# Order of masks and projections, the engine that forms x2, the layout of the last norm, and the place of the constants in an eight-core transformer layer

## What was changed

Seven things are altered. (1) In the attention VectorE masks before it evicts projections, and the cost table that spreads the fills is made from the columns that ScalarE exponentiates; six fills go ahead of the first scores. (2) GpSimd does both operations of x2, and the buffers of x2 no longer rotate; the weight loads of the ring are placed between those operations. (3) The first statistics are left out behind the first rest job and then caught up two at a time. (4) The second half's last norm is done with tokens on partitions: TensorE transposes the residual against an identity, and ScalarE and VectorE evict with scale and bias per token. (5) Its sums over the first 15 feature tiles are copied and turned by one-row matmuls ahead of the last tile. (6) The constants are fetched behind the inputs, not ahead of them. (7) The second half goes to an output tensor of its own, `yt`, with tokens as rows.

```diff
-        cost.append(sum(0.1 + 0.9 * (512 - first_col(h, kt + a)) / 512 for a in range(2))
-                    + (1.2 if 2 * d + 1 == LAST[gi] else 0.0))
+        cols = [512 - first_col(h, kt + a) for a in range(2)]
+        matmuls = 0.35 + sum(0.00125 * c for c in cols)
+        exps = sum(0.165 + 0.00167 * c for c in cols) + (0.6 if kt < 4 else 0.0)
+        cost.append(0.45 + max(0.0, exps - matmuls))
...
+    x2s = [[at(f"x2s0_{m}", (202 + m if m < 2 else 4 * ((m - 2) // 3) + 1 + (m - 2) % 3) * KB, 512, BF16) for m in range(16)],
+           [at(f"x2s1_{m}", (84 + m if m < 12 else 52 + m) * KB, 512, BF16) for m in range(16)]]
...
-        t.wait_ge(pre, 32)
...
+        t.wait_ge(pre, 32)
+        t.wait_ge(ve_k, 5)
         for k in range(16):
             job(0, k)
+        t.wait_ge(ve_k, 8)
         t.wait_ge(sc_v, 8)
         t.wait_ge(gp_ones, 2)
+        for j, k in FILLS[0][:6]:
+            job(j, k)
         for d in range(NS // 2 + 1):
             if d < NS // 2:
                 scores(2 * d)
                 scores(2 * d + 1)
-                for j, k in FILLS[d]:
+                for j, k in FILLS[d][0 if d else 6:]:
...
-                while next_b < JOBS[j][1]:
-                    behind(0, next_b)
-                    next_b += 1
+                for b in range(2):
+                    if j != REST[0][0] and next_b < JOBS[j][1]:
+                        behind(0, next_b)
+                        next_b += 1
...
+        def by_token(q):
+            if q < 4:
+                t.wait_ge(ve_var, 1)
+            elif q == 5:
+                t.wait_ge(ve_r2, 32)
+            elif q >= 6:
+                if q % 2 == 0:
+                    t.wait_ge(sc_yk, q // 2 - 2)
+                else:
+                    t.wait_ge(ve_yk, q // 2 - 2)
+            for a in range(4):
+                i = t.matmul(pK[q % 6][:, 128 * a:128 * a + 128],
+                             res3[1][:, 4 * (q // 4) + a, 128 * (q % 4):128 * (q % 4) + 128], ident[:, :],
+                             start=True, stop=True)
+            i.then_inc(pe_k, 1)
...
+        t.wait_ge(id_in, 16)
+        t.wait_ge(gp_one, 1)
+        t.wait_ge(sc_row, 2)
+        for b in range(4):
+            t.matmul(pSum[1][:, b:b + 1], sum_row[0:1, 128 * b:128 * b + 128], one_f[0:1, 0:1],
+                     start=(b == 0), stop=False)
+        t.wait_ge(ve_r2, 32)
+        for b in range(4):
+            t.matmul(pSum[1][:, b:b + 1], res3[1][:, 15, 128 * b:128 * b + 128], ones128[:, 0:1],
+                         start=False, stop=(b == 3))
+        for b in range(4):
+            t.matmul(pSq[1][:, b:b + 1], sq_row[0:1, 128 * b:128 * b + 128], one_f[0:1, 0:1],
+                     start=(b == 0), stop=False)
+        t.wait_ge(sc_sq2, 32)
+        for b in range(4):
+            i = t.matmul(pSq[1][:, b:b + 1], sq_t[1][:, 128 * b:128 * b + 128], ones128[:, 0:1],
+                         start=False, stop=(b == 3))
+        i.then_inc(pe_row, 1)
+        for q in range(6):
+            by_token(q)
...
-                s.wait_ge(ve_x2, 16)
+                s.wait_ge(gp_x2, 16)
+            else:
+                s.wait_ge(x2_out[0], 256)
...
+            if d == 30:
+                s.wait_ge(pe_st2, 31)
+                s.copy(out=sum_row[0:1, :], in_=pSum[1][0:1, :]).then_inc(sc_row, 1)
+                s.copy(out=sq_row[0:1, :], in_=pSq[1][0:1, :]).then_inc(sc_row, 1)
...
+        for q in range(0, 16, 2):
+            s.wait_ge(pe_k, q + 1)
+            s.activation(out=yk_t[q][:, :], in_=pK[q % 6], func=AF.Identity, scale=rstd_k[:, q % 4:q % 4 + 1],
+                         bias=bias_k[:, q % 4:q % 4 + 1]).then_inc(sc_yk, 1)
...
                 if LAST[gi] + 5 == 2 * d:
                     apply(gi)
+            if 1 <= d < NS // 2 + 1:
+                for n in (2 * d - 2, 2 * d - 1):
+                    if on_diagonal(n):
+                        mask(n)
             if d < NS // 2:
                 for j, k in FILLS[d]:
                     if k == 15:
                         take(j)
             if 1 <= d < NS // 2 + 1:
-                for n in (2 * d - 2, 2 * d - 1):
-                    if on_diagonal(n):
-                        mask(n)
                 if 2 * d - 1 == LAST[STEPS[2 * d - 1][0]]:
                     drain(STEPS[2 * d - 1][0])
         v.wait_ge(pe_c, 1)
@@ -808,14 +877,6 @@
             v.wait_ge(ve_msq1, h + 1)
             v.scalar_tensor_tensor(out=rstd1[h][:, :], in0=pX[1], scalar=float(1.0 / D), in1=rstd1[h][:, :],
...
-            if m >= 4:
-                normal(0, m - 4)
-        for m in range(12, 16):
-            normal(0, m)
...
-            if i in (5, 6):
-                for q in range(8 * i - 40, 8 * i - 32):
-                    normal(1, q)
...
+        def outputs1():
+            v.wait_ge(pe_row, 1)
+            v.tensor_scalar(out=mean_k[:, :], in0=pSum[1][:, 0:4], scalar1=float(1.0 / D), scalar2=None,
+                            op0=ALU.mult).then_inc(ve_mk, 1)
+            v.wait_ge(ve_mk, 1)
+            v.tensor_tensor(out=var_k[:, :], in0=mean_k[:, :], in1=mean_k[:, :], op=ALU.mult).then_inc(ve_msq, 1)
+            v.wait_ge(ve_msq, 2)
+            v.scalar_tensor_tensor(out=var_k[:, :], in0=pSq[1][:, 0:4], scalar=float(1.0 / D), in1=var_k[:, :],
+                                   op0=ALU.mult, op1=ALU.subtract).then_inc(ve_var, 1)
+            v.wait_ge(sc_rstd2, 2)
+            v.scalar_tensor_tensor(out=bias_k[:, :], in0=mean_k[:, :], scalar=-1.0, in1=rstd_k[:, :],
+                                   op0=ALU.mult, op1=ALU.mult).then_inc(ve_bias, 1)
+            for q in range(1, 16, 2):
+                v.wait_ge(pe_k, q + 1)
+                if q == 1:
+                    v.wait_ge(ve_bias, 1)
+                v.tensor_scalar(out=yk_t[q][:, :], in0=pK[q % 6], scalar1=rstd_k[:, q % 4:q % 4 + 1],
+                                scalar2=bias_k[:, q % 4:q % 4 + 1], op0=ALU.mult, op1=ALU.add).then_inc(ve_yk, 1)
...
-        moments(0)
-        outputs(0, 0, 8)
+        moments0()
+        outputs0(0, 8)
         residual(30)
-        outputs(0, 8, 16)
+        outputs0(8, 15)
         residual(31)
-        moments(1)
-        outputs(1, 0, 2)
-        outputs(1, 2, 16)
+        outputs0(15, 16)
+        outputs1()
...
-        g.dma_start(out=cst[:, 0:512], in_=dcst).then_inc(pre, 16)
         for c in range(8):
             g.dma_start(out=xb[:, 2 * c:2 * c + 2, 0:512], in_=xk[:, 2 * c:2 * c + 2, 0:512]).then_inc(xa_in[c], 16)
             g.dma_start(out=wkv3[:, 2 * c:2 * c + 2, :],
                         in_=dwkv.rearrange("k p n -> p k n")[:, 2 * c:2 * c + 2, :]).then_inc(kv_in[c], 16)
-            if c == 0:
-                g.dma_start(out=fmisc[:, :], in_=dfm).then_inc(pre, 16)
+        g.dma_start(out=cst[:, 0:512], in_=dcst[:, 0:512]).then_inc(pre, 16)
+        g.dma_start(out=fmisc[:, :], in_=dfm).then_inc(pre, 16)
...
+        def normal(h, m):
+            if m == 0:
+                g.wait_ge(sc_rs, h + 1)
+            if h == 0 and m >= 2:
+                g.wait_ge(pe_f, NQ_JOBS + 16 + (m - 2) // 3 + 1)
+            if (h, m) == (1, 12):
+                g.wait_ge(ve_xm, 32)
+            g.wait_ge(gp_sub, 16 * h + m + 1)
+            g.tensor_tensor(out=x2s[h][m][:, :], in0=r3[h][:, m, :], in1=rstd1[h][:, :],
+                            op=ALU.mult).then_inc(gp_x2, 1)
+
+        for m in range(17):
+            if m < 16:
+                center(0, m)
+            if m >= 1:
+                normal(0, m - 1)
+            if m >= 4 and m % 2 == 0:
+                load9((m - 4) // 2)
+        load9(7)
+        for m in range(17):
+            if m < 16:
+                center(1, m)
+            if m >= 1:
+                normal(1, m - 1)
+            if m in (2, 4, 5, 8, 9):
+                load9((2, 4, 5, 8, 9).index(m) + 8)
+        for n in range(SLOTS + 4, len(later)):
+            if n == len(later) - 8:
+                g.wait_ge(pe_z, 128)
+                g.dma_start(out=ident[:, :], in_=dcst[:, 512:640]).then_inc(id_in, 16)
+                g.memset(one_f[:, :], 1.0).then_inc(gp_one, 1)
             load9(n)
-        for m in range(16):
-            center(1, m)
-            if m == 3:
-                load9(8)
-            if m in (7, 13):
-                load9(9 if m == 7 else 11)
-                load9(10 if m == 7 else 12)
-        for n in range(SLOTS + 4, len(later)):
```

More of the change, by code:

```diff
@@ L90, in host_prepare @@
         np.kron(_hadamard(64), np.eye(2, dtype=np.float32)),
-        (kk <= qq).astype(np.float32)], axis=1))
+        (kk <= qq).astype(np.float32), np.eye(128, dtype=np.float32)], axis=1))
     shards = [np.ascontiguousarray(x[c * T:(c + 1) * T, :].T.reshape(16, 128, T))
@@ L214, in build_program @@
     dwd = nc.dram_tensor("wd", [16, 4, 128, 2048], F32, kind="ExternalInput").ap()
-    dcst = nc.dram_tensor("cstall", [128, 512], F32, kind="ExternalInput").ap()
+    dcst = nc.dram_tensor("cstall", [128, 640], F32, kind="ExternalInput").ap()
```

(131 more changed lines are left out.)

## The program it belongs to

```python
def layer(x):                      # x: 4 x 2048 x 2048, 32 heads of 64, 8 KV heads
    q, k, v = x @ Wq.T, x @ Wk.T, x @ Wv.T        # causal, window 1024, segments of 1024
    a = softmax(mask(q @ k.T / 8)) @ v
    x2 = layernorm(x + a @ Wo.T)
    h = hadamard(x2 * SU_ug) / 64                 # over 2048
    u = h @ W_up.T   * (Ws_up * 64)               # 2048 -> 8192
    g = h @ W_gate.T * (Ws_gate * 64)
    z = hadamard(silu(g) * u * SU_dp) / 64        # over 8192
    return layernorm(x2 + z @ W_down.T * (Ws_down * 64))
```

## Where the time went without the edit

| What | before |
|---|---|
| time, median of 3 runs | 1969.38 us (1968.33 to 1970.07) |
| the profiled execution's own time | 1969.99 us |
| its span, slowest core (core 1) | 1968.5 us |
| spans of the 8 cores | 1950.0 to 1968.5 us |
| TensorE busy | 1848.3 us, 94% |
| VectorE / ScalarE / GpSimd busy | 390.8 / 478.8 / 179.3 us |
| 90 to 390 us (attention): TensorE busy | 265.7 of 300 us |
| 520 to 600 us (start of up and gate): TensorE busy, granted clock | 62.9 of 80 us, 0.85 |
| 1500 to 1900 us (down projection): TensorE busy, granted clock | 398.8 of 400 us, 1.00 |
| 1921 to 1968 us (end): TensorE, VectorE busy, moved | 19.3, 41.8 of 47 us, 179 GB/s |

### One profiled run, no edit

The page is one execution under the profiler, slowest core; times in us unless marked ns, Lnnn a source line. Parts: engine busy times, 40 slices in busy tenths (PEclk is TensorE's granted clock), DMA queues, the critical chain, the costliest instruction groups (busy, mean ns, idle before and its releaser), DMA issues.

```text
span 1968.5 us, 24582 instructions; the slowest of 8 cores (1950.0 to 1968.5 us)
## 1 busy us (share of the span) xinstructions
PE 1848.3 (94%) x9026; PEld 808.7 (41%) x9026; DVE 390.8 (20%) x635; ACT 478.8 (24%) x723; POOL 179.3 (9%) x292
## 2 busy tenths in 40 slices
PE   5998889999879999999999999999989999999994
PEld 2333333344334444444444444444433444444441
DVE  0133333227351110111111111101144000000008
ACT  0166667554211111111111111111143000000001
POOL 3000000012500000000000000000000000000000
PEclk9999999999889999999999999999999999999997
DMA  9425640615978787878787878778761455445424
GB/s 147 72 44 87 97 75 1 182 35 95 150 135 95 94 94 90 95 88 95 90 96 90 97 91 95 93 91 96 87 76 28 74 94 91 70 83 94 83 54 171
DMA packets 85266, 178.02 MB, mean 90 GB/s; under 512 B 12288, under 2 KB 45184, under 8 KB 85152
## 3 DMA queue, kind: packets, MB, share of 16 engines
q0 software_dynamic: 40064, 130.29, 50.3%
q1 hardware_dynamic: 45088, 46.17, 12.3%
HBM read 273.01 MB, written 12.59 MB: 145 GB/s over the span
## 4 chain that ended last, share of the span: by engine, by line
PE 83%; DVE 4%; issue 4%; DMA 4%; ACT 3%; POOL 1%; SPq 0%; DVEq 0%; ACTq 0%; POOLq 0%
PE ps L549 22%; PE ps L533 22%; PE ps L611 20%; PE ps L389 9%; PE ps L402 2%; DMA wkv<-wkv 2%; DVE zmix L860 2%; ACT e L642 2%; PE ps L418 2%; PE ps L519 1%; DMA zin<-zst 1%; PE ps L421 1%; PE ps L565 1%; DVE yt L888 1%; PE ps L446 1%
## 5 line engine op out<-in xcount | busy, mean ns | idle before, releaser
L549 PE MATMUL ps<-xm,wslot 128*128 128x512 bf16 x2048 | 465.9, 380 | 0.0
L533 PE MATMUL ps<-xm,wslot 128*128 128x512 bf16 x2048 | 465.5, 380 | 0.0
L611 PE MATMUL ps<-zmix,wslot 128*128 128x512 bf16 x2048 | 457.0, 379 | 0.9 <-DVE zmix L860 0.9
L549 PEld LDWEIGHTS ps<-xm,wslot 128*128 128x128 bf16 x2048 | 200.9, 98 | 243.6 <-issue 3.8
L533 PEld LDWEIGHTS ps<-xm,wslot 128*128 128x128 bf16 x2048 | 200.7, 98 | 242.6 <-issue 2.0
L611 PEld LDWEIGHTS ps<-zmix,wslot 128*128 128x128 bf16 x2048 | 200.1, 98 | 243.1 <-issue 1.8
L852 DVE SCALAR_TENSOR_TENSOR hact<-ps,fmisc,silu 128x512 bf16<-128x512 f32 x128 | 96.0, 750 | 775.6 <-ACT silu L702 775.6
L702 ACT ACTIVATE silu<-ps,fmisc 128x512 f32<-128x512 f32 x128 | 88.2, 689 | 368.0 <-PE ps L549 368.0
L692 ACT CAST zt<-ps 128x512 bf16<-128x512 f32 x128 | 75.1, 587 | 404.4 <-PE ps L519 401.4
L642 ACT ACTIVATE e<-ps 128x1024 bf16<-128x1024 f32 x192 | 148.5, 809 | 86.0 <-PE ps L402 85.7
L389 PE MATMUL ps<-xbuf,wq 128*128 128x512 bf16 x512 | 126.4, 381 | 1.4 <-DVE kbuf L741 1.4
(11 more groups left out here) (81 smaller groups left out, 863.7 us busy)
## 6 DMA issues: line engine op xcount, KB each, us to landing
wslot<-wu POOLq DMA_DIRECT2D x68, 512.0 KB, 10.8
wslot<-wg POOLq DMA_DIRECT2D x68, 512.0 KB, 8.4
wslot<-wd POOLq DMA_DIRECT2D x64, 512.0 KB, 5.5
zmix<-zt SPq DMA_DIRECT2D x256, 64.0 KB, 8.2
wq<-wq POOLq DMA_DIRECT2D x16, 512.0 KB, 5.2
wo<-wo POOLq DMA_DIRECT2D x16, 512.0 KB, 10.0
r<-x SPq DMA_DIRECT2D x8, 1024.0 KB, 10.1
y<-yt SPq DMA_DIRECT2D x32, 256.0 KB, 2.5
```

The lines of the kernel that those rows point to most:

```text
L533: mm = t.matmul(pU[i % 2], w93[at_u % SLOTS][:, k, :], xm3[half][:, k, :], start=(k == 0), stop=(k == 15))
L549: mm = t.matmul(pG[i % 2], w93[at_g % SLOTS][:, k, :], xm3[half][:, k, :], start=(k == 0), stop=(k == 15))
L611: mm = t.matmul(pU[d % 2], w93[at_d % SLOTS][:, v % 16, :], z3[half][:, v, :], start=(v == 0), stop=(v == 63))
```

## Expected

The prediction took TensorE to bound the kernel, idle where the change acts. Savings of 18 (attention), 3 (statistics), 21 (feed-forward start), 1 (start) and 13 (end) make 56 us, less 2 us for a different slowest core: 1915 us, range 1901 to 1934 us.

## On the chip

The kernel now needs 2.9% less time.

The changed kernel takes 1912.49 us (median of 4 runs, 1910.32 to 1913.83) beside 1969.72 us before on the same chip. The ratio is 0.9709, 95% interval 0.9693 to 0.9726: it is 57 us faster.

A forecast was written before the change was run, and what follows sets the result against it.

The forecast's parts named there:

- 18 us saved in all: Attention: masks ahead of evictions remove most of TensorE's 20.2 us mask waits, some returning as waits for ScalarE; 18 us saved.
- 13 us from the arithmetic by tokens: End of the kernel: 16 evictions shared by two engines, then the stores and small moments; 13 us saved.
- stores of 4.2 MB in about 10 us: End of the kernel: after some 6 us of compute, the last stores bound it, 4.2 MB in about 10 us.
- The ramp of the feed-forward: Feed-forward start, between the halves: 22 us of waits and about 3 us of clock saved, 4 us lost: 21 us.
- 4 us lost to late weights: Feed-forward start: GpSimd's work doubles, so the fourteenth weight block and x2 stores arrive only just in time; 4 us lost.
- the two waits: Feed-forward start: TensorE's 9.3 us wait for the turned input and 12.5 us for a gated product should both vanish.
- the term of 3 us: Feed-forward start: about 3 us more saved from the clock, which stood at 0.85 in that stretch.
- The way to a slower kernel: Feed-forward ramp: GpSimd and VectorE slow each other, weights and x2 stores come late for every block; 1975 us, chance 0.03.
- 3 us were forecast for the statistics: Behind the attention: TensorE waits 4.6 us for squares; skipping the first statistics saves about 3 us.
- 1 us was forecast: Start: the 12.3 us wait for constants is mostly hidden under input transfers; moving 0.4 MB behind them gives 1 us.
- The deduction of 2 us for a different slowest core: Whole kernel: 2 us taken off the summed saving of 56 us because a different core may be slowest.

## Afterwards

### Why the prediction was right, and where it was wrong

The forecast was 1915 us (1901 to 1934 us) for a kernel that took 1912.5 us. The direction and the total were right, but two terms of the sum were off by 13 and 14 us, in opposite directions.

**The main cause of the 57 us is the attention.** It took 251.7 us instead of 282.5 us (means of the 8 cores), 30.8 us less. With the evictions put back ahead of the masks alone it took 21.0 us more, with the old cost table alone 9.4 us more, with both 28.4 us more. The prediction had the mechanism of the masks right: TensorE waited 20.2 us for them, and 20.3 us came back with the order. It also expected some of that to return as waits for ScalarE, "18 us saved in all", and that is nearly what the masks give with the old table: 19.0 us (280.1 to 261.1 us), while the wait for exponentials grows from 9.2 to 12.7 us. What failed is that the sum stopped there. The new table spreads the fills by what ScalarE needs and saves another 9.4 us, with a wait for exponentials of 2.7 us, and the prediction gave it no term. The last 2.4 us come from something that no run separated.

**The end was the missed step.** The prediction expected 13 us from the arithmetic by tokens. The arithmetic did shrink as it said, from about 26 us to 10.6 us behind the last matmul's start, yet the end took 30.3 us instead of 29.5 us. Two things took the gain. GpSimd now issues half of the last stores and drains for 8.6 us behind them, on the path, a cost that the sum did not have; before, its drain was over 64 us ahead of the end. With all these stores issued by SyncE the end took 21.9 us (beside 29.3 us with GpSimd's share, on the same chip) and the kernel 1902.5 us. And the step "stores of 4.2 MB in about 10 us" was mis-sized: they took 16.4 to 18.8 us (224 to 255 GB/s). Ten microseconds would have asked for 420 GB/s, and in the kernel before the slowest core stored at 377 to 386 GB/s, so even that rate, kept up, gives 11 us. The likely reason for the rest, argued and not isolated, is that the tiles are now ready at the same time on all eight cores: with the same end code the rate rose to 268 to 314 GB/s in the two kernels whose cores ended 11 and 14 us apart. The Trainium skill, HBM Reference, section "Specifications (TRN2)", gives a core about 358 GB/s when both cores of a pair stream. That would be an estimate of 11.7 us; these stores stayed below that rate, so the measurement decides. With the new end alone on the old kernel the ratio was 0.9986 (0.9975 to 0.9996).

**The ramp of the feed-forward held in its mechanism, and in its size on the slowest core.** The step was 22 us of waits and 3 us of clock saved, 4 us lost to late weights, 21 us in all. The up and gate stage became 14.1 us shorter in the mean and about 20 us on the core that was slowest (944.7 to 924.3 us). Of the two waits, one fell from 9.8 to 0.4 us and the other, 12.5 us, is gone; and waits for weight blocks of 6.2 us came. The matmuls behind the two waits had run at the lower clock level and taken about 4.7 us more than at the higher one (an estimate, from the starts of these matmuls and of the same ones at full clock), which is the term of 3 us. Together, 21.9 and 4.7 less 6.2 us, that is the 20 us. With x2 put back on VectorE and the loads where they were, the stage took 17.1 us more, TensorE waited 16.0 and 11.4 us again, and the granted clock of its first 112 us fell from 1.00 to 0.88. The forecast took its waits from one core; the wait for the turned input was 9.8 us there but 0.7 to 6.5 us on the other seven, so the mean gain is smaller. That GpSimd needs 1.27 us for what VectorE did in 0.68 us cost at most the 6.2 us of late weights; whether these come from GpSimd's longer program or from the transfers, which kept the DMA engines busy in that stretch (a share of 0.98), no run separated. The way to a slower kernel that the prediction named, GpSimd and VectorE slowing each other, did not show: GpSimd's subtraction took 1.30 us in the mean, 1.29 us before, and VectorE's sum for the first residual 0.69 us both times.

**Small terms.** The output projection gained 5.0 us, where 3 us were forecast for the statistics: the wait for squares fell by 3.3 us, and the granted clock between 330 and 390 us was 0.94 on the slowest core and is 1.00 now. The start gained 2.8 us, where 1 us was forecast; removing a 12.3 us wait for constants uncovered an 11.6 us wait for the inputs. Part of the 2.8 us may be a difference between executions: on one chip the stage took 79.1 us with the constants first and 77.6 us with them last, 1.5 us apart. The deduction of 2 us for a different slowest core had the wrong sign: the cores drew together, and the slowest gained 5.7 us beyond the mean.

So the total was right by luck: an attention under-counted by 13 us and an end over-counted by 14 us cancelled each other.

### What to carry to other kernels

Put small operations that gate TensorE ahead of evictions that nothing needs yet, and spread filler matmuls by what the other engine lacks; here the two were worth 21.0 and 9.4 us and nearly added up. Before an engine is given work at the very end, look at what its program does behind its last instruction: a drain that was free over 60 us ahead of the end cost 7 to 8 us when it came last. And shortening the arithmetic ahead of stores is worth only what the stores leave, so their rate must be taken with all eight cores storing at once.

### What the runs showed of the hardware

GpSimd's drain at the end of the block took 8.8 to 12.0 us on the 8 cores of the kernel before, and 8.557 us on every core of the six kernels in which it followed GpSimd's own last stores. What made it cost time was its place, not its length.

The rate of the last stores hung on how close together the cores ended: 224 to 255 GB/s with the cores 4 us apart, 281 to 314 GB/s with the cores up to 11 us apart, from the same queues and the same layout; with x2 put back, the same end code and the cores 14 us apart, it was 268 to 310 GB/s. That the sharing of HBM is the reason was argued from these numbers and not isolated.
